# Mixture stage in two groups of batches, its gate normalization on scaling vectors beside the linear attention; a first load of one batch

**Trace summary.** How to read it: one execution, slowest core, us unless ns; L and a number is a source line. 1 busy time by engine, 2 the same in 40 slices (tenths; PEclk the granted TensorE clock), 3 DMA queues, 4 the chain that set the end, 5 groups by cost and what they waited for, 6 DMA issues and landing times.

```text
span 818.5 us, 11107 instructions
## 1 busy us (share of the span) xinstructions
PE 688.6 (84%) x3532; PEld 456.7 (56%) x3532; DVE 477.4 (58%) x1288; ACT 367.8 (45%) x958; POOL 353.6 (43%) x511
## 2 busy tenths in 40 slices
PE   1989999999999999999973589999698886752698
PEld 1435555555555555555542467777477775651577
DVE  2455766666566665756452345555357778446942
ACT  1356656556564565646550055555335344100122
POOL 4454464564645746447352345553324454310000
PEclk9999999999999999999997789999999999755799
DMA  8800000000000000000000100003000000000003
GB/s 287 242 2 1 1 0 1 1 1 1 1 0 1 2 1 1 2 1 0 1 2 0 52 1 0 2 1 104 0 1 2 0 1 2 1 0 0 0 1 103
DMA packets 17672, 16.78 MB, mean 21 GB/s; under 512 B 4048, under 2 KB 16592, under 8 KB 17616
## 3 DMA queue, kind: packets, MB, share of 16 engines
q1 hardware_dynamic: 16608, 15.55, 6.1%
q10 hardware_dynamic: 1008, 0.53, 0.2%
HBM read 13.99 MB, written 2.10 MB: 20 GB/s over the span
## 4 chain that ended last, share of the span: by engine, by line
PE 70%; DVE 15%; ACT 6%; POOL 4%; issue 3%; DMA 1%; POOLq 0%; SPq 0%; ACTq 0%; DVEq 0%
PE bank L1687 17%; PE bank L1734 7%; PE bank L1742 6%; PE bank L1757 5%; PE bank L892 4%; PE bank L1766 4%; PE bank L1723 3%; PE bank L937 2%; PE bank L924 2%; PE bank L1145 2%; ACT attn L1592 2%; PE bank L1056 2%; PE bank L1180 2%; PE bank L1154 2%; PE bank L946 2%
## 5 line engine op out<-in xcount | busy, mean ns | idle before, releaser
L1292 POOL TENSOR_SCALAR attn<-attn,recip_a 128x512 f32<-128x512 f32 x128 | 89.0, 708 | 113.8 <-DVE recip_a L1436 113.8
L1592 ACT ACTIVATE attn<-attn,negmax 128x512 f32<-128x512 f32 x128 | 91.4, 715 | 84.8 <-DVE negmax L1430 84.8
L1687 PE MATMUL bank<-arena 128*128 128x512 f32 x256 | 123.1, 611 | 2.6 <-ACT arena L1546 2.6
L1286 POOL TENSOR_TENSOR rnorm<-sumsq,half 128x8 f32<-128x8 f32 x48 | 79.1, 1648 | 46.5 <-DVE sumsq L1412 46.3
L1430 DVE CUSTOM_DVE_ANT_0 attn<-bank,mask_row 128x512 f32<-128x512 f32 x128 | 83.2, 687 | 21.1 <-PE bank L1734 18.7
L1687 PEld LDWEIGHTS bank<-arena 128*128 128x128 f32 x256 | 45.8, 193 | 57.7 <-issue 52.8
L1734 PE MATMUL bank<-arena 64*128 64x512 f32 x256 | 72.3, 641 | 2.1 <-ACT arena L1563 1.9
L1742 PE MATMUL bank<-ident,attn 128*128 128x128 f32 x512 | 67.5, 274 | 4.9 <-DVE probsT L1442 2.5
L1742 PEld LDWEIGHTS bank<-ident,attn 128*128 128x128 f32 x512 | 57.9, 141 | 23.5 <-POOL attn L1292 14.2
L342 POOL TENSOR_TENSOR arena<-arena,recip_b 128x512 f32<-128x512 f32 x32 | 33.3, 1052 | 57.2 <-DVE recip_b L471 57.2
L1442 DVE COPY late<-bank 128x512 f32<-128x512 f32 x32 | 22.0, 688 | 47.3 <-PE bank L1742 26.7
(11 more groups left out here) (216 smaller groups left out, 1495.0 us busy)
## 6 DMA issues: line engine op xcount, KB each, us to landing
head_tab<-in_head_weights SPq DMA_DIRECT2D x1, 3072.0 KB
c_all<-in_ctx SPq DMA_DIRECT2D x4, 512.0 KB, 9.9
x_all<-in_x SPq DMA_DIRECT2D x4, 512.0 KB, 10.1
head_tab<-in_L_ffn_experts SPq DMA_DIRECT2D x1, 2048.0 KB, 8.3
out<-x_all SPq DMA_DIRECT2D x8, 256.0 KB, 2.1
arena<-in_L_xattn_Wkv SPq DMA_DIRECT2D x2, 512.0 KB, 9.7
h_all<-in_L_xattn_Wq SPq DMA_DIRECT2D x1, 512.0 KB, 9.0
h_all<-in_L_xattn_Wo SPq DMA_DIRECT2D x1, 512.0 KB, 13.0
```

Source lines behind the costliest of these rows:

```text
L1286: pool_.tensor_tensor(rnorm[:, i, :], sumsq[:, i, :], half[:, 0:HA], ALU.pow).then_inc(a_rn, 1)
L1292: pool_.tensor_scalar(pr, pr, recip_a[:, n, side:side + 1], 1.0, ALU.mult, ALU.mult)\
L1592: act_.activation(pr, pr, ACT.Exp, bias=negmax[:, n, side:side + 1], scale=-1.0, accum_out=rowsum[:, n, side:side + 1]).then_inc(a_ex, 1)
L1687: last = pe_.matmul(banks[bank][:, :], xT_a[:, k, P * t:P * t + P], w[:, k, :], start=k == 0, stop=k == ND - 1)
```

**Old kernel.**

- time, median of 3: 819.41 us
- profiled execution: 820.22 us, span 818.5 us
- busy TensorE / VectorE / ScalarE / GpSimd: 688.6 / 477.4 / 367.8 / 353.6 us
- chain that ended last: PE 70%, DVE 15%, ACT 6%, POOL 4%, issue 3%, DMA 1%
- mean granted TensorE clock: 0.94

**Computes.**

```python
# linear attention (third layer), per batch and head, LayerNorm on q, k, v
kv = einsum('bhnd,bhne->bhde', k_prime, vh)
z = 1.0 / (einsum('bhnd,bhd->bhn', q_prime, k_prime.sum(axis=-2)) + EPS_K)
att = einsum('bhnd,bhde,bhn->bhne', q_prime, kv, z)
x = x + tanh(g_xattn[1]) * layernorm(att @ dense_w + dense_b)

# mixture (fourth layer) on the normalized x
gate_logits = einsum('bnd,de->bne', x, gate_w)
t = log(clip(gate_logits, 1e-6))
for _ in range(8):                                   # sinkhorn
    t = t - logsumexp(t, axis=-2, keepdims=True)     # over the tokens
    t = t - logsumexp(t, axis=-1, keepdims=True)     # over the experts
vals, idx = top_k(swapaxes(exp(t), -1, -2), 32)      # 32 tokens of each expert
outputs = einsum('ebmd,edf->ebmf', x[b_idx, idx], experts) * vals
routed_back = zeros_like(x).at[b_idx, idx].set(outputs)   # one of equal indices stays
x = x + tanh(g_ffn[1]) * routed_back
```

**Patch.**

- The batches fall into two groups, 0 to 3 and 4 to 7. The sinkhorn no longer rescales the gates: each of 16 half-rounds computes only a scaling vector, columns or rows, by two small matmuls on the unchanged gates and one or two VectorE operations; the rows' vector is applied once at the end.
- The half-rounds of group 0 and its choice of tokens stand between the steps of the linear attention's last batches; those of group 1 between the gather, expert and scatter matmuls of group 0's first batches.
- The gather's one-hot tiles come from the scatter's, transposed on TensorE; the scatter's are made by GpSimd, no longer by VectorE. The fp16 spread of the picks is gone.
- The experts run by batch: stationary tiles of 32 columns (32 tokens of one expert), four of them beside one another in the output's partitions, so that the result stands by slot and the transposes back fall away.
- At the start, one batch of context and x is loaded ahead of the first weights, the second behind the key and query weights. ScalarE runs one Exp of one column as soon as the identity is there, and TensorE 40 transposes of the identity into unused banks.
- In the first stage, the transposes of the normalized x go to bank 0 instead of 7, with other waits.

The core of the diff:

```diff
+GROUPS = ((0, 4), (4, B))
+HALVES = 2 * SINKHORN
...
+            for g, (b0, b1) in enumerate(GROUPS):
+                need(pool, e_cols, g + 1)
+                for b in range(b0, b1):
+                    for half_e in range(2):
+                        last = pool_.tensor_scalar(put[:, b, half_e, :], token_row[:, :], slot_cols[:, 0, b, half_e:half_e + 1],
+                                                   1.0, ALU.is_equal, ALU.mult)
+                    last.then_inc(e_put, 1)
...
+            def scales(g, h):
+                b0, b1 = GROUPS[g]
+                n = b1 - b0
+                need(dve, e_half_ps, HALVES * g + h + 1)
+                if h % 2 == 0:
+                    ch.step(dve_.reciprocal(col_recip[0:E * n, 0:n], banks[2][0:E * n, 0:n]))
+                    ch.wait()
+                    dve_.tensor_tensor(col_scale[0:E * n, g, 0:n], expert_block[0:E * n, 0:n], col_recip[0:E * n, 0:n],
+                                       ALU.mult).then_inc(e_half, 1)
+                else:
+                    dve_.reciprocal(row_scale[:, :, b0:b1],
+                                    banks[2][:, B:B + NT * n].rearrange("p (t b) -> p t b", t=NT)).then_inc(e_half, 1)
...
+            def top_eight(g, r):
+                n = GROUPS[g][1] - GROUPS[g][0]
+                cut = slice(8 * r, 8 * r + 8)
+                if r == 0:
+                    need(dve, e_gT_ps, g + 1)
+                    gates_now = banks[2][0:E * n, 0:S]
+                else:
+                    gates_now = left_e[0:E * n, r % 2, :]
+                ch.step(dve_.max(picked[0:E * n, g, cut], gates_now))
+                ch.wait()
+                ch.step(dve_.max_index(picked_at[0:E * n, g, cut], picked[0:E * n, g, cut], gates_now))
+                ch.wait()
+                if r < M // 8 - 1:
+                    ch.step(dve_.match_replace(left_e[0:E * n, (r + 1) % 2, :], picked[0:E * n, g, cut], gates_now, -1.0))
+                    ch.wait()
...
+            def winners(b, t):
+                if t == 0:
+                    need(dve, e_putT_ps, b + 1)
+                if b == 0:
+                    dve.wait_ge(c_kv_ps, B)
+                ch.step(dve_.tensor_tensor_reduce(out=keyed[:, b % 2, t, :], in0=banks[PUT_BANK[b % 2]][:, S * t:S * t + S],
+                                                  in1=slot_key[:, :, :].rearrange("p e m -> p (e m)"), scale=1.0,
+                                                  scalar=0.5, op0=ALU.mult, op1=ALU.max,
+                                                  accum_out=winner[:, b % 2, t:t + 1]))
...
+                        if half_step is not None:
+                            scales(0, half_step)
...
-            def sinkhorn(i):
-                need(dve, e_col_ps, i + 1)
-                ch.step(dve_.reciprocal(recip_col[:, :, :], banks[0][:, 0:B * E].rearrange("p (b e) -> p b e", e=E)))
-                ch.wait()
-                ch.step(dve_.tensor_tensor(gate_e[:, :, :, :], gate_e[:, :, :, :],
-                                           recip_col[:, :, :].unsqueeze(1).broadcast_to([P, NT, B, E]), ALU.mult))
-                ch.wait()
-                ch.step(dve_.tensor_reduce(sum_row[:, 0, :], flat, AX, ALU.add))
-                ch.wait()
-                ch.step(dve_.reciprocal(sum_row[:, 1, :], sum_row[:, 0, :]))
-                ch.wait()
-                dve_.tensor_tensor(flat, flat, across(sum_row[:, 1, :], E), ALU.mult).then_inc(e_gate, 1)
-            sinkhorn(0)
-            per = ch.n - start
...
-            for g in range(2 * B):
-                dve_.tensor_scalar(put[:, g // 2, g % 2, :], token_row[:, :], slot_cols[:, 0, g:g + 1], None,
-                                   ALU.is_equal).then_inc(e_put, 1)
...
-                xt = x_all[:, NT * b:NT * b + NT, :]
-                dve_.scalar_tensor_tensor(xt, banks[2 + b % 2][:, :].rearrange("p (t n) -> p t n", n=D), gates[:, 3:4],
-                                          xt, ALU.mult, ALU.add).then_inc(e_x, 1)
+            clip(0)
+            out_bias(B - 3)
+            keys(B - 1)
+            scales(0, 0)
+            queries(B - 1)
+            scales(0, 1)
+            divide(B - 2, 2)
+            scales(0, 3)
+            own_sums(B - 1)
+            scales(0, 4)
...
+            out_bias(B - 1)
+            scales(0, 13)
+            row_stats(B - 2)
+            scales(0, 14)
+            scales(0, 15)
...
+            row_norm(B - 2)
+            top_eight(0, 1)
+            row_stats(B - 1)
+            top_eight(0, 2)
+            row_norm(B - 1)
+            top_eight(0, 3)
+            picks(0)
+            columns(0)
+            clip(1)
+            for h in range(HALVES):
+                scales(1, h)
+                if h in WINNERS:
+                    winners(*WINNERS[h])
+                if h in TAKES:
+                    takes(TAKES[h])
+                if h == 10:
+                    expert_residual(0)
...
+            for b in range(4, B):
+                winners(b, 0)
+                winners(b, 1)
+                takes(b)
+                expert_residual(b - 1)
+            expert_residual(B - 1)
...
+            def copy_y(b):
+                act.wait_ge(e_y_ps, b + 1)
+                need(act, e_o_ps, b - 1)
+                for half_e in range(2):
+                    last = act_.activation(y_e[:, b % 2, half_e, :], banks[4][:, D * half_e:D * half_e + D],
+                                           ACT.Copy, scale=slot_cols[:, 1, b, half_e:half_e + 1])
+                last.then_inc(e_y, 1)
...
+            def sums(g, h):
+                b0, b1 = GROUPS[g]
+                n = b1 - b0
+                need(pe, e_half, HALVES * g + h)
+                if h == 0:
+                    need(pe, e_gate, g + 1)
+                    if g == 0:
+                        pe.wait_ge(c_kp, B)
+                    else:
+                        need(pe, e_cols, g)
+                if h == 1:
+                    need(pe, e_kT, g + 1)
+                for t in range(NT):
+                    if h % 2 == 0:
+                        last = pe_.matmul(banks[2][0:E * n, 0:n], rows_of(gate_e, t, g), row_scale[:, t, b0:b1],
+                                          start=t == 0, stop=t == NT - 1)
+                    else:
+                        last = pe_.matmul(banks[2][:, B + n * t:B + n * t + n], gateT_e[0:E * n, g, P * t:P * t + P],
+                                          col_scale[0:E * n, g, 0:n], start=True, stop=True)
...
+            def experts(b, half_e):
+                if half_e == 0:
+                    need(pe, e_xg, b + 1)
+                    need(pe, e_y, b)
+                    if b == 0:
+                        pe.wait_ge(e_in, 16)
+                        pe.wait_ge(c_aT, B)
+                for k in range(ND):
+                    for j in range(4):
+                        e = 4 * half_e + j
+                        last = pe_.matmul(banks[4][M * j:M * j + M, D * half_e:D * half_e + D],
+                                          xgT[:, b % 2, k, M * e:M * e + M], w_exp[:, e, k, :], start=k == 0,
+                                          stop=k == ND - 1)
+                if half_e:
+                    last.then_inc(e_y_ps, 1)
...
-            def column_sums(i):
-                need(pe, e_gate, i + 1)
-                for t in range(NT):
-                    last = pe_.matmul(banks[0][:, 0:B * E], ones[:, :], gate_e[:, t, :, :], start=t == 0,
-                                      stop=t == NT - 1)
-                last.then_inc(e_col_ps, 1)
...
-            for e in range(E):
...
-                for f in range(ND):
+            for b in range(*GROUPS[0]):
+                gate_logits(b)
+            transposes_q(B - 1)
+            turn_gates(0)
+            sums(0, 0)
+            numerators(B - 2)
+            sums(0, 1)
...
+            sums(0, 13)
+            gate_logits(B - 4)
+            sums(0, 14)
+            sums(0, 15)
+            gate_logits(B - 3)
+            turn_gated(0)
+            transposes_row(B - 2)
+            gate_logits(B - 2)
+            transposes_row(B - 1)
+            gate_logits(B - 1)
+            turn_picks(0)
+            turn_gates(1)
+            sums(1, 0)
+            turn_put(0)
+            sums(1, 1)
+            turn_put(1)
+            sums(1, 2)
+            gather(0, 0)
+            sums(1, 3)
+            gather(0, 1)
+            sums(1, 4)
+            turn_put(2)
+            experts(0, 0)
...
+            for b in range(4, B):
                 for half_e in range(2):
-                    for f in range(ND):
-                        last = pe_.transpose(banks[b % 2][:, D * half_e + P * f:D * half_e + P * f + P],
-                                             yT[:, f, b, 4 * half_e:4 * half_e + 4, :], ident[:, :])
-                last.then_inc(e_y_ps, 1)
...
-                last.then_inc(e_o_ps, 1)
+                    for k in range(ND):
+                        gather(b + 1, k)
+                if b + 2 < B:
```

(265 more changed lines are left out.)

162 lines of the change are left out of this document (76 added, 86 removed).

**Estimate beforehand.** The prediction took the kernel as bound by latency, then TensorE, with everything after 726.8 us on the path. From 819.4 it took 15 behind the logits, added 8 in the attention and took 4 at the start: 808 us, range 793 to 823.

**Outcome.** Run time went down by 1.3%.

The changed kernel takes 809.15 us (median of 4 runs, 807.09 to 810.45), beside 819.68 us for the kernel before on the same chip: ratio 0.987, 95% interval 0.9848 to 0.9892. The profiled execution took 810.45 us, its span is 808.7 us. The first fence has lines of the page of the changed kernel, busy shares and granted clock in 40 slices.

A forecast was written before the change was run, and what follows sets the result against it.

The forecast's parts named there:

- the charge for the attention's tail: Linear attention: the first group's 16 half-rounds and part of its choice between its steps cost 8 us, about 0.5 each.
- The load of one batch and the early Exp: Start: the 7.28 us first load is halved and 1.28 us of ScalarE moves ahead, about 4 us back.
- The rest of the first stage I take as unchanged.: First stage beyond its start: no gain or loss was given to it.
- What lies behind the last logits: Mixture after the last gate logits: about 76 us in the new order instead of about 92, a gain of 15.
- the second group's pipeline: End of the mixture: gather, experts and scatter for four batches take 27 us, then 4 us of last residual and store.
- the risk of 32-column tiles that overlap in pairs only: Expert matmuls: tiles overlapping no better than pairs would cost 14 us more, half of it behind the second group.
- The half-rounds of the second group: Behind the last logits: 16 half-rounds of about 1.7 us, 28 us, with most expert work of batches 0 to 3 in the gaps.
- The strongest way to a slower kernel that the forecast named: Attention and experts: half-rounds stall over 1 us each and 32-column tiles overlap only in pairs, about 826 us; slower had chance 0.19.
- Two readings of the trace before: Kernel before: the last expert matmul ends near 815 us; 128 64-column tiles of 385 ns in 31.1 us overlap at least in pairs.

**Why the prediction was right.**

The time was forecast as 808 us, in a range of 793 to 823, and came out at 809.15. The main cause: the start and the first stage finish 13 us earlier (its last output projection at 423.5 us and not 436.6; 4.8 of it come from the start, 8.3 from transposes moved to another bank), and with these parts alone, the mixture as before, the kernel takes 805.11 us, ratio 0.9794. The mixture's new order, alone, is worth nothing measurable (818.13 us, ratio 0.9983, interval 0.9962 to 1.0004). The sum came so near by luck: a term put at nothing was worth 8.3 us, the charge for the attention's tail was 9.1 short, and these two, the largest errors, nearly cancel.

- **The load of one batch and the early Exp: about 4 us back.** Right. The first load lasts 4.80 us and not 7.28, the 1.28 us of ScalarE leave the chain, and the first key projections start at 15.52 us and not 19.85, 4.3 us earlier.
- **"The rest of the first stage I take as unchanged."** Wrong, by 8.3 us. The diff moves the transposes of the normalized x in each batch from bank 7 to bank 0, and the forecast gave that no term. Before, TensorE waited 0.8 us in six batches for ScalarE to empty bank 7 (5.0 us in the list of waits), and the next key transposes waited for the bank in turn: in one batch they start 3.16 us after the ones before (185.97 and 189.13 us), and 1.81 after the change (179.74 and 181.55). The distance between the output projections of two batches fell from 50.70 to 49.31 us, six times, and the stretch from 335.1 to 326.8; with bank 7 and its waits put back alone the distance is 50.70 again, the stretch 337.2, the 4.9 us of waits return, and the kernel takes 814.28 us. That row of waits was in the trace of the kernel before.
- **The first group's 16 half-rounds (each one step of the gates' normalization) and its choice of tokens, put into the attention's tail: 8 us, about 0.5 for each.** Mis-sized: 17.1 us (139.3 to 156.4 from the second layer's last output projection to the last gate logits). The charge had no term for the tail's clock. The granted clock falls to 0.50 for the last 44 us, where the kernel before had 0.83 and 0.69; output projections of 8 instructions take 3.7 to 3.8 us and not 1.7 to 3.3. With 112 idle transposes in TensorE's waits, everything else as changed, the clock there is 0.90 to 1.00, the tail is 9.1 us shorter, and the kernel takes 797.56 us. Its tail is still 8.0 us longer than before, but that is no measurement of the charge: the idle transposes lie in it, and its clock is higher than the one before. At that clock, 12 half-rounds left out took 4.4 us away, 0.37 each.
- **What lies behind the last logits: 76 us and not 92.** Measured 80.3, and 76.2 with the idle transposes, where the clock came back earlier. Most parts held: the second group's pipeline from its first gather at 777.75 us to its last residual at 804.86 took 27.1 us, as forecast, and the experts took 60 ns an instruction, so that the risk of 32-column tiles that overlap in pairs only didn't come true. The half-rounds of the second group took 32 us (730.55 to 762.67) and not 28, with the clock at 0.50 until about 750 us.
- **The strongest way to a slower kernel that the forecast named:** half-rounds that stall the attention's chain by over 1 us each. That was near: 17.1 / 16 = 1.07 us for each, the low clock and the choice of tokens included. Leaving out 12 of 16 took 8.7 us from the tail, 0.73 each. Without the unforeseen move to bank 0 the kernel took 814.28 us, 5 us more than the whole change.
- **Two readings of the trace before.** The work that ends near 815 us is the scatter with its last residual; the expert matmuls, which the forecast named there, end at 796.1 (782.02 + 14.08). And that the 64-column tiles run in pairs doesn't follow from 128 of 385 ns in 31.1 us: the full tiles of the experts overlap as much in the records, 64 of 381 ns in 14.08 us. It is true by the order of time: two such tiles start 0.01 us apart, and the next two 0.21 us later. Neither reading moved the sum.

How much of the tail's 17.1 us belongs to the clock can't be given as one number: the idle transposes take 9.1 of it away and lie on the chain themselves, and the clock's course differs between kernels with the same mixture (tail 152.7 us with the clock at 0.70 and 0.58 when the first part of the change is undone). Why the clock falls at one place and not at another was not settled. The Trainium skill, "TensorE: Matmul & The Clock Gate", Part 1, says: "the default state is throttled, and activity releases the throttle." The run with idle transposes agrees, with the clock at 0.90 to 1.00 where it was 0.50. Yet in the stretch at 0.50 the profile shows TensorE busy 16.3 us of 20, and no run here shows why that did not keep the clock up.

**What to carry to other kernels.**

When work is put between the steps of a chain that waits, price its matmuls at the clock that the chain will have afterwards, and look at the granted clock of that stretch; idle transposes in the waits are a cheap test of what it costs, and here they won 12 us. Read the whole diff for shared banks and waits: one short wait per batch, taken away, was worth 8.3 us of the first stage, while the new order of the last stage alone was worth nothing measurable. Split a change into its parts before believing its sum; here one part alone was faster (805.11 us, 0.979 of the kernel before) than the whole (809.15 us, 0.987).

**What was not expected of the hardware.**

- TensorE stood at the lower clock for some 65 us while the profile showed it busy over three quarters of the time: 0.50 from 685 to 728.8 us, and still until about 750.
- More instructions made the kernel faster: 112 transposes whose result nobody reads, 797.56 us and not 809.15.
- The same one-hot tile (128x256 from a row and a column) takes GpSimd 1144 ns, with a multiplication by 1 as second operation, and took VectorE 348 without one.
